# Routing weights moved ahead of the third product in a state-space and mixture-of-experts kernel, both decays in PSUM, three shared banks

**Trace summary.** One profiled execution on the slowest core, in us unless ns is written; L12 is line 12 of the kernel. 1 busy time (PEld: TensorE's weight loads), 2 busy tenths in 40 slices (PEclk: granted clock), 3 DMA queues, 4 the chain that ended last, 5 costly groups with the idle time before them and its releaser, 6 DMA issues. The chain is left out here.

```text
span 1519.7 us, 29053 instructions
## 1 busy us (share of the span) xinstructions
PE 1468.1 (97%) x9510; PEld 1243.9 (82%) x9510; DVE 1410.5 (93%) x2834; ACT 1229.2 (81%) x1841; POOL 849.4 (56%) x508
## 2 busy tenths in 40 slices
PE   4888999999999999999999999999999999999998
PEld 3676888888888898888889888888988888898887
DVE  4869999999999999999999999999999999999843
ACT  5978897888889798888979888897988889787331
POOL 4975564765556476555647655563765556376100
PEclk8999999999999999999999999999999999999999
DMA  5230102113111211211121121112203120201000
GB/s 185 90 103 26 64 29 98 43 37 98 35 57 43 92 43 37 97 36 58 43 92 43 39 96 36 58 42 71 91 9 98 36 75 18 99 15 57 1 8 8
DMA packets 50505, 87.52 MB, mean 58 GB/s; under 512 B 4663, under 2 KB 32820, under 8 KB 50356
## 3 DMA queue, kind: packets, MB, share of 16 engines
q1 hardware_dynamic: 49556, 82.52, 16.9%
q10 hardware_dynamic: 800, 3.14, 0.6%
HBM read 80.93 MB, written 4.72 MB: 56 GB/s over the span
## 5 line engine op out<-in xcount | busy, mean ns | idle before, releaser
L640 POOL TENSOR_TENSOR hb<-soft,bbc 128x1024 f32<-128x1024 f32 x256 | 628.2, 2480 | 21.0 <-DMA bbc<-b_rows 13.7
L1109 PEld LDWEIGHTS eo_bank<-w_sb,gated 128*128 128x128 f32 x3840 | 469.1, 192 | 30.6 <-issue 17.5
L1109 PE MATMUL eo_bank<-w_sb,gated 128*128 128x128 f32 x3840 | 486.3, 275 | 2.7 <-DVE o L926 1.9
L689 ACT ACT_TABLE_LOAD x299 | 383.6, 1283 | 5.3
L850 DVE SCALAR_TENSOR_TENSOR acc<-turn,c_sb,acc 128x256 f32<-128x256 f32 x900 | 375.2, 472 | 3.9 <-PE turn L1042 2.7
L838 DVE TENSOR_TENSOR_SCAN hb<-decay_bank,hb 128x512 f32<-128x512 f32 x256 | 310.0, 1211 | 24.7 <-POOL hb L640 17.0
L787 ACT ACTIVATE s<-h 128x512 f32<-128x512 f32 x384 | 221.7, 598 | 124.7 <-PE h L1093 119.0
L838 DVE TENSOR_TENSOR_SCAN hb<-decay,hb 128x512 f32<-128x512 f32 x256 | 318.9, 1275 | 2.0 <-ACT decay L769 1.8
L1042 PE MATMUL turn<-ident,hb 128*128 128x128 f32 x2048 | 289.1, 274 | 25.7 <-DVE hb L838 18.9
L1042 PEld LDWEIGHTS turn<-ident,hb 128*128 128x128 f32 x2048 | 241.6, 142 | 69.2 <-DVE hb L838 23.1
L917 DVE TENSOR_TENSOR gated<-h,s 128x512 f32<-128x512 f32 x384 | 253.2, 676 | 27.3 <-PE h L1093 17.1
(11 more groups left out here) (105 smaller groups left out, 1510.6 us busy)
## 6 DMA issues: line engine op xcount, KB each, us to landing
bbc<-b_rows SPq DMA_DIRECT2D x128, 512.0 KB, 5.3
x_in<-x_dram SPq DMA_DIRECT2D x16, 256.0 KB, 3.0
x_cur<-x_dram SPq DMA_DIRECT2D x16, 256.0 KB, 6.6
out_dram<-o SPq DMA_DIRECT2D x15, 256.0 KB, 2.6
gated<-w_all_dram ACTq DMA_DIRECT2D x1, 1534.5 KB, 7.0
hb<-w_all_dram ACTq DMA_DIRECT2D x1, 1534.5 KB, 11.8
w_sb<-w_all_dram SPq DMA_DIRECT2D x5, 192.0 KB
b_rows<-cbT SPq DMA_DIRECT2D x16, 32.0 KB, 1.6
```

The costliest lines, as they stand in the source:

```text
L640: pool.tensor_tensor(hb[:, arg % HB_RING, :, :], du[:, h, :].unsqueeze(1).broadcast_to((P, GN, TOK)), bbc[:, r, :].rearrange("p (n t) -> p ...
L689: act.preload_act_table_set(table)
L1109: mm = pe.matmul(eo_bank[:, blk * P:(blk + 1) * P], gated[:, k % GATED_RING, blk * P:(blk + 1) * P], w3_sb[:, pair, :], start=(n == 0), st ...
```

**Timings so far.**

| | us |
|---|---|
| median of three runs | 1525.03 |
| lowest, highest | 1522.51, 1525.9 |
| span of the profiled execution | 1519.7 |
| what lies around that span, as median less span | 5.3 |
| busy PE, PEld | 1468.1, 1243.9 |
| busy DVE, ACT, POOL | 1410.5, 1229.2, 849.4 |

**Reference program.**

```python
x_and_res = x @ W_in                              # 128 -> 512
u, res = silu(first 256), last 256
delta = softplus(u @ W_delta + b_delta)
Bm, Cm = u @ W_B, u @ W_C                          # 16 states
h = exp(delta * A) * h + delta * Bm * u            # along the 256 tokens, 256 x 16 states
y = (sum over states of h * Cm + u * D) * silu(res)
x = x + y @ W_out
gate = xn @ Wg.T + bias; the 4 largest of 8 -> softmax -> weights, 0 for the rest
out = swiglu(xn, Ws1, Ws2, Ws3)                    # shared expert, hidden size 341
    + sum over 8 experts e of weights[e] * swiglu(xn, W1[e], W2[e], W3[e])
x = x + out                                        # swiglu: (silu(x W1) * (x W2)) W3
```

**Patch.**

- The hidden columns are laid out anew: of each group the first 256 columns of each of three experts fill six whole tiles, and the three rests of 85 columns fill two mixed tiles. The 24 hidden tiles are handled in 12 pairs: in each group three pairs of one expert each and one mixed pair. The first pair is the shared expert's first 256 columns.
- The routing weights, with a column of ones for the shared expert, are transposed by PE (`wT`, nine rows of 512), copied by ACT, stored to DRAM (`w_out`) and read back spread over the partitions (`wbc`: a row of 512 per whole pair, in a ring of four; four pieces per mixed pair). POOL multiplies each pair of gated tiles by them in place (`wmul`, 11 per tile, 128x1024; the first pair needs none).
- `w3` accumulates all 24 hidden tiles, whole, in `eo_bank` (48 steps of two products per tile of tokens), and one DVE instruction (`out`) adds x1. `ev`, `weigh`, `gather` and `last` are gone.
- Both decays go to PSUM, one bank each; the SBUF ring of decays is gone. Three shared banks in strict turn serve h1, h2 and all steps that used `side`.
- x1 has two buffers, the silu ring six; B and the weights have two DRAM buffers. DVE's gate step is cut in four (`ga` to `gd`), and x1's statistics are a step of their own.
- The orders are written out anew for all tiles, without a loop body.
- W1 and W2 are loaded by 6 transfers each from ACT's queue, 2 in all before.

```diff
-DA_RING = 8
+WHOLE = 2 * P
+REST = HID - WHOLE
+PAIRS = NK // 2
+GROUP_PAIRS = GROUP_TILES // 2
+WEIGHED = PAIRS - 1
+WHOLES = [q - 1 for q in range(1, PAIRS) if q % GROUP_PAIRS < GROUP]
+MIXED = [q - 1 for q in range(1, PAIRS) if q % GROUP_PAIRS == GROUP]
+SPANS = [(0, 0, REST, 0), (0, REST, P, 1), (1, 0, 2 * REST - P, 1), (1, 2 * REST - P, 3 * REST - P, 2)]
-S_RING = 4
-H_RING = 3
+S_RING = 6
+WB_RING = 4
+SHARED_BANKS = 3
+SHARERS = {"xT": 1, "wi": NH, "wi_res": NH, "dz": NH, "bt": 1, "ct": 1, "yT": NH, "wo": 1, "x1T": 1, "gate": 1,
+           "wT": 1, "h1": NK, "h2": NK}
...
 DVE_ORDER, tile 8 to tile 9 (the new order)
+8:scan1.15 8:sum.17.18 7:gated.5 8:sum.19.20 8:scan0.15 8:sum.21.22.23 7:gated.6.7 8:sum.24.25.26 7:gated.8 9:scan0.0
...
+def share_banks(entries):
+    bank, before, holder = {}, {}, [None] * SHARED_BANKS
+    turn, kept = 0, SHARED_BANKS - 1
+    summing = False
+    for entry in entries:
+        t, step, arg = entry
+        if step in SHARERS:
+            bank[entry], before[entry], holder[turn] = turn, holder[turn], entry
+            turn = (turn + 1) % SHARED_BANKS
+        elif step == "accum":
+            if arg == 0:
+                before[entry] = holder[kept]
+                summing = True
+            holder[kept] = entry
+            if arg == 2 * 2 * NS // 2 - 1:
+                summing = False
+        if summing and turn == kept:
+            turn = 0
+    return bank, before
...
-        decay = sb("decay", [P, DA_RING, TOK])
+        wT = sb("wT", [NX, TOK])
+        wb = sb("wb", [P, WB_RING, TOK])
+        wb_mixed = sb("wb_mixed", [P, 2, TOK])
-        h_bank = [bank(f"h_{i}") for i in range(H_RING)]
-        decay_bank = bank("decay_bank")
-        side = bank("side")
+        shared = [bank(f"shared_{i}") for i in range(SHARED_BANKS)]
+        decay_bank = [bank(f"decay_{i}") for i in range(GN)]
+        sum_bank = [eo_bank, shared[SHARED_BANKS - 1]]
...
+                    elif step == "w_out":
+                        sp_eng.wait_ge(wT_ready, t + 1)
+                        sp_eng.dma_start(w_rows[t % 2].rearrange("(e t) -> e t", e=NX), wT[:, :]).then_inc(w_stored, 16)
+                    elif step == "wbc":
...
+                        if arg in WHOLES:
+                            n = WHOLES.index(arg)
+                            old = n - WB_RING
+                            wait_if(sp_eng, weighed, WEIGHED * (t + old // len(WHOLES)) + WHOLES[old % len(WHOLES)] + 1)
+                            sp_eng.dma_start(wb[:, n % WB_RING, :],
+                                             rows[GROUP * grp + j, :].partition_broadcast(P)).then_inc(wb_in[n % WB_RING], 16)
...
-                    elif step == "gather" and not ending(turn):
...
+                    elif step == "wmul":
+                        at = 2 * (arg + 1)
+                        pool.wait_ge(gated_ready, NK * t + at + 2)
+                        tiles = gated[:, at % GATED_RING:at % GATED_RING + 2, :]
+                        if arg in WHOLES:
+                            n = WHOLES.index(arg)
+                            pool.wait_ge(wb_in[n % WB_RING], 16 * len(WHOLES) // WB_RING * t + 16 * (n // WB_RING + 1))
+                            weight = wb[:, n % WB_RING, :].unsqueeze(1).broadcast_to((P, 2, TOK))
+                        else:
+                            for part in range(len(SPANS)):
+                                pool.wait_ge(wb_mixed_in[part], 16 * (len(MIXED) * t + MIXED.index(arg) + 1))
+                            weight = wb_mixed[:, :, :]
+                        pool.tensor_tensor(tiles, tiles, weight, ALU.mult).then_inc(weighed, 1)
...
-                        wait_before(act, scanned[i], turn, NU, arg if i == 0 else arg - DA_RING + 1)
-                        dst = decay_bank[:, :] if i == 0 else decay[:, arg % DA_RING, :]
-                        act.activation(dst.rearrange("p (b t) -> p b t", t=SEQ)[:, :, 1:],
+                        wait_if(act, scanned[i], NU * t + arg)
+                        act.activation(decay_bank[i][:, :].rearrange("p (b t) -> p b t", t=SEQ)[:, :, 1:],
...
-                    elif step == "weigh" and not ending(turn):
...
-                            for i in range(TT):
-                                dve.scalar_tensor_tensor(o[:, i, :], eo[:, i, :], w[:, i, arg - 1:arg], o[:, i, :],
-                                                         ALU.mult, ALU.add).then_inc(ev_done, 1)
+                    elif step == "out":
+                        dve.wait_ge(w3_done, W3_STEPS * (t + 1))
+                        wait_if(dve, out_stored, 16 * t)
+                        eo = eo_bank[:, :].rearrange("p (t d) -> p t d", t=TT)
+                        halves = 2 if t == NT - 1 else 1
+                        for half in range(halves):
+                            blks = slice(TT // halves * half, TT // halves * (half + 1))
+                            dve.tensor_tensor(o[:, blks, :], eo[:, blks, :], x1[:, t % 2, blks, :], ALU.add)\
+                               .then_inc(out_done, 1)
...
+            def bank_free(t, step, arg):
+                last = holder_before[t, step, arg]
+                if last is not None:
+                    at, held, n = last
+                    reader, per = READER[held]
+                    pe.wait_ge(reader, per * at + (per if held in ("gate", "accum") else n + 1))
...
                     elif step == "w3":
-                        e, blk = divmod(arg, TT)
+                        q, blk = divmod(arg, TT)
...
+                        if blk == 0 and q == 0:
+                            pe.wait_ge(gated_ready, NK * t + 2)
+                        elif blk == 0:
+                            pe.wait_ge(weighed, WEIGHED * t + q)
+                        for k in (2 * q, 2 * q + 1):
                             mm = pe.matmul(eo_bank[:, blk * P:(blk + 1) * P],
-                                           gated[:, k % GATED_RING, blk * P:(blk + 1) * P], w3_sb[:, pair, :],
-                                           start=(n == 0), stop=(n == len(TILES[e]) - 1))
+                                           gated[:, k % GATED_RING, blk * P:(blk + 1) * P], w3_sb[:, k, :],
+                                           start=(arg == 0 and k == 0), stop=(arg == W3_STEPS - 1 and k == NK - 1))
```

1341 lines of the change are left out of this document (746 added, 595 removed).

**Estimate beforehand.** PE and DVE were both read as full; the new floor was 83.6 us per tile (PE, and ACT with its pacing), plus 0.7. Span 102 + 67 + 1096 + 79 + 94 = 1438, with 5.3 around it 1443 us; 8-in-10 range 1410 to 1490.

**Outcome.** The edit saved 2.2% of the run time.

The changed kernel takes 1490.69 us (median of 4 runs, 1489.81 to 1491.13) where the kernel before takes 1523.77 us beside it (4 runs, 1521.09 to 1525.9). The ratio is 0.9779, with a 95% interval of 0.9762 to 0.9796. So it is faster, by 33 us, where 82 were forecast; the time lies 0.7 us above the range. The profiled execution took 1491.13 us, 1.8 around its span of 1489.3, so the 5.3 us carried over in the prediction were 3.5 too many.

The account below looks back on a forecast made before the run.

Parts of the forecast that it names:

- the 5.3 us carried over in the prediction: Around the profiled span: the old kernel's median of 1525.0 less its span of 1519.7, added unchanged to the new span.

Follow-up runs that it names:

- s1_wsp: The 12 transfers of W1 and W2 issued by SP behind its small loads, not by ACT, against the changed kernel: 1483.74 us.

**What to carry to other kernels.**

When a change takes work off the engines that ran without a gap, don't set the new time at the busiest engine's own work: here 5.0 us came off PE's own work per tile, and 2.5 of them came back as waits between four engines with fixed orders. Measure holes from the starts of PE's instructions in the middle, not from its busy share, and compare each distance only with those that follow the same instructions: grouped by the earlier instruction's line alone, the kernel before shows 2.0 us of holes per tile, of which 1.4 are the ordinary spacing, most of it behind input projections. And test a bound by lightening engines in pairs and all together: each alone gave 14 us at most, all four 61, so single tests would have missed most of it.

A DVE scan with two SBUF inputs and GpSimd's work slow each other; move one of the scan's operands to PSUM before giving GpSimd more (197 us here). Issue bulk loads from the engine that has no work at the start. The kernel with the 12 transfers on SP beats both kernels, at 1483.74 us and 0.9742 [0.9723, 0.9761] of the kernel before.

**What the runs showed of the hardware beyond that.**

- An issue of a transfer isn't of one price. From ACT's queue the first six took 0.50 to 0.53 us each, the next six 0.56 to 2.34; from SP's they took 0.43 to 1.02 in s1_wsp, the later ones again longer.
- TensorE's clock stood at its lower level for much of the start (0.76 of full on the mean to 42 us, 0.75 from 90 to 117, 0.73 in tile 1's stretch). Raising it to 0.94 in the first 42 us with idle matmuls left the first scan where it was.
- The distance between the starts of two 512-column products of one fill depends on what went before them: 0.23 us behind another fill, 0.31 behind a 128-column product, 0.63 behind an input projection, in both kernels.
- The exclusion between DVE and POOL costs both: scans 2.08 for 1.20 us, POOL products 2.77 for 2.38.
